# The start-up stage of an adapter and attention kernel, rebuilt around half-width key and query parts

**Trace summary.** How to read it: one execution, slowest core, us unless ns; L and a number is a source line. 1 busy time by engine, 2 the same in 40 slices (tenths; PEclk the granted TensorE clock), 3 DMA queues, 4 the chain that set the end, 5 groups by cost and what they waited for, 6 DMA issues and landing times. The chain is left out here.

```text
span 958.2 us, 20699 instructions
## 1 busy us (share of the span) xinstructions
PE 890.0 (93%) x6472; PEld 659.6 (69%) x6472; DVE 703.1 (73%) x1901; ACT 703.9 (73%) x1667; POOL 702.8 (73%) x407
## 2 busy tenths in 40 slices
PE   3746889999999999999999999999999999999987
PEld 1425565777777776787777776787777777677765
DVE  4645787878778787878778787888778787675742
ACT  2435888978788787978788787978788787867641
POOL 1417997889788886978688886979788887885700
PEclk7877999999999999999999999999999999999998
DMA  5299969876897769776897769776897669765300
GB/s 158 79 263 335 293 221 256 241 237 200 254 290 206 230 210 255 238 238 198 249 291 209 231 208 270 228 238 200 245 267 214 220 195 274 238 192 166 100 12 11
DMA packets 147950, 207.41 MB, mean 216 GB/s; under 512 B 14385, under 2 KB 62322, under 8 KB 147842
## 3 DMA queue, kind: packets, MB, share of 16 engines
q1 hardware_dynamic: 145474, 204.12, 71.9%
q10 hardware_dynamic: 2368, 1.97, 0.8%
HBM read 185.05 MB, written 20.99 MB: 215 GB/s over the span
## 5 line engine op out<-in xcount | busy, mean ns | idle before, releaser
L492 POOL TENSOR_TENSOR bias_s<-mask_f,bias_s 128x1024 f32<-128x1024 f32 x256 | 601.2, 2372 | 132.5 <-DMA bias_s<-in_bias 132.2
L1371 DVE CUSTOM_DVE_ANT_0 bias_s<-sc,bias_s 128x512 f32<-128x512 f32 x512 | 347.6, 684 | 175.7 <-PE sc L823 165.3
L996 ACT ACTIVATE bias_s<-bias_s,mx 128x512 f32<-128x512 f32 x512 | 371.2, 725 | 91.4 <-DVE mx L1371 89.3
L830 PE MATMUL tp<-ident,bias_s 128*128 128x128 f32 x2048 | 311.5, 275 | 6.4 <-ACT pT L1002 3.4
L830 PEld LDWEIGHTS tp<-ident,bias_s 128*128 128x128 f32 x2048 | 252.1, 142 | 88.9 <-issue 15.0
L1002 ACT COPY pT<-tp 128x512 f32<-128x512 f32 x335 | 194.9, 582 | 100.6 <-PE tp L830 98.1
L823 PE MATMUL sc<-stk,stq 128*128 128x512 bf16 x512 | 196.4, 384 | 24.9 <-DVE mx L1371 14.2
L752 PE MATMUL la<-w_s,act_s 128*128 128x256 f32 x512 | 128.2, 380 | 0.2 <-DVE act_s L1328 0.2
L788 PE MATMUL pv<-pT,v_all 128*32 128x256 f32 x2048 | 124.3, 383 | 0.0
L1378 DVE COPY pT<-tp 128x512 f32<-128x512 f32 x177 | 121.1, 684 | 3.7 <-PE tp L830 3.6
L737 PE MATMUL lc<-hT,w_s 128*128 128x256 f32 x464 | 121.2, 385 | 2.5 <-ACT hT L951 1.9
(11 more groups left out here) (175 smaller groups left out, 797.1 us busy)
## 6 DMA issues: line engine op xcount, KB each, us to landing
bias_s<-in_bias SPq DMA_DIRECT2D x256, 512.0 KB, 4.6
stk<-k_parts SPq DMA_DIRECT2D x128, 96.0 KB, 3.9
stq<-q_parts SPq DMA_DIRECT2D x126, 96.0 KB, 4.1
k_parts<-kb SPq DMA_DIRECT2D x32, 192.0 KB, 2.3
q_parts<-qb SPq DMA_DIRECT2D x30, 192.0 KB, 2.4
xT<-in_x_t SPq DMA_DIRECT2D x8, 512.0 KB, 7.2
k_parts<-kb SPq DMA_DIRECT2D x32, 128.0 KB, 2.3
stk<-k_parts SPq DMA_DIRECT2D x64, 64.0 KB, 4.3
```

Source lines behind the costliest of these rows:

```text
L492: pool.tensor_tensor(tile, mask_f[:, :, :], tile, ALU.subtract).then_inc(s["masked"], 1)
L830: last = pe.transpose(tp[n % 2][:, kt * P:(kt + 1) * P], bias_s[:, n // 2 % NB, n % 2, kt * P:(kt + 1) * P], ident[:, :])
L996: act.activation(tile, tile, ACT.Exp, bias=mx[:, t:t + 1], scale=-1.0, accum_out=sums[:, j, head_of(hh):head_of(hh) + 1]).then_inc(s["prob ...
L1371: dve.tensor_tensor_reduce(out=tile, in0=sc[t % 2][:, :], in1=tile, scale=1.0, scalar=BIG, op0=ALU.add, op1=ALU.min, accum_out=mx[:, t:t + ...
```

**Timings so far.**

| | us |
|---|---|
| time, median of 3 runs | 959.73 |
| the profiled execution's own time | 960.01 |
| its span | 958.2 |
| PE busy in the span | 890.0 |
| DVE / ACT / POOL busy | 703.1 / 703.9 / 702.8 |
| PE busy in the first 60 us | 28.62 |
| PE busy from 60 to 85 us | 15.16 |
| PE busy from 85 to 110 us | 21.48 |
| PE busy from 300 to 900 us | 592.91 |

**Task.**

```python
# L0: adapter with one expert per batch element      x: (8, 512, 256)
hidden = gelu(x @ down_W.T + down_b)                       # A = 64
expert_out = hidden @ expert_W[idx].T + expert_b[idx]
hidden = where(valid, expert_out, hidden) + domain_emb[idx]
x = layernorm(hidden @ up_W.T + up_b + x) * ln_gamma + ln_beta
# L1: modulated attention and feed-forward           H = 16 heads of 16, F = 1024
scale, shift = split(silu(sin_emb(timestep)) @ W_ada + b_ada)
x = ln(x) * (1 + scale) + shift
q, k, v = x @ Wq + bq, x @ Wk + bk, x @ Wv + bv
scores = q @ k.T / 4 + attention_bias                      # bias: (8, 16, 512, 512), 128 MB
probs = softmax(where(mask, -inf, scores))
x = x + (probs @ v) @ Wo + bo
x = x + gelu2((ln(x) * g2 + beta2) @ W1 + b1) @ W2 + b2
```

**Patch.** The modulation rows of batch element 0 are made by PE on all 128 partitions (`first_embedding`, `first_modulation`) instead of being stored to DRAM and broadcast back; the rows of the other elements still go that way. The experts of batches 1 to 7 are formed by POOL instead of DVE. The setup on DVE is reordered, and the turning angles come ahead of the first expert. Keys and queries of the first stage are made, split and stored by halves of 8 heads (256 columns) in six PSUM banks, the first halves of both chunks first. The mask and four bias tiles are loaded ahead of the modulation store, heads 0 and 1 are masked ahead of the loop, and the later loads of the first stage stand in another order. The adapter's down projection of batch 1 moves behind the values.

```diff
-        ada_r = pt0[0:B, 2688:3200]
+        ada_r = pt0[:, 2688:3200]
...
+        emb0 = pT[1][:, 0, 1, :].rearrange("p (j n) -> p j n", j=2)
...
+        def early_bank(what, m):
+            return {("k0", 0): lb, ("k1", 0): sc[1], ("q0", 0): tp[0],
+                    ("k0", 1): la, ("k1", 1): sc[0], ("q0", 1): pv}[what, m]
...
-        k_out = [sem(f"k_out{m}") for m in range(2)]
+        k_out = [[sem(f"k_out{e}{m}") for m in range(2)] for e in range(2)]
+        q0_out = sem("q0_out")
...
+            def store_early_keys(c, m):
+                if m == 0:
+                    sp.wait_ge(s["half_lo"], c + 1)
+                else:
+                    sp.wait_ge(s["d_k"], c + 1)
+                cols = slice(m * CH, (m + 1) * CH)
+                sp.dma_start(k_d[c, m, 0:3].rearrange("n p t -> p n t"), kb[c][:, :, cols]).then_inc(k_out[c % 2][m], 16)
+                sp.dma_start(k_d[c, m, 3:5].rearrange("n p t -> p n t"), kb[c][:, 0:2, cols]).then_inc(k_out[c % 2][m], 16)
...
                 sp.wait_ge(s["q_out"], 32 * (i + 1))
+                if i == 0:
+                    sp.wait_ge(q0_out, 16)
...
-                            (ada_r, b_ada.to_broadcast([B, 2 * D]))])
+                            (ada_r, b_ada.to_broadcast([P, 2 * D]))])
...
             load_xt(1)
+            load_mask(0)
+            for n in range(4):
+                load_bias(n)
             sp.wait_ge(s["emb_ready"], 1)
             load("emb_out", [(emb_d, emb_s)])
-            sp.wait_ge(s["emb_out"], 16)
-            load_mod(0)
-            load("b2_in", [(b2_r[:, :], b2.to_broadcast([P, D]))])
-            load_mask(0)
-            load_bias(0)
-            load_bias(1)
-            store_keys(0)
+            store_early_keys(0, 0)
+            store_early_keys(1, 0)
             load_half_keys(0, 0, 0)
-            store_keys(1)
             load_half_keys(0, 0, 1)
             load_x(2)
-            load_bias(2)
+            store_early_keys(0, 1)
+            store_early_keys(1, 1)
+            load_keys(0, 1)
             load_queries(0, 1)
-            load_keys(0, 1)
             load_mod(1)
-            load_bias(3)
-            load_queries(0, 2)
-            load_keys(0, 2)
             load_bias(4)
             load_bias(5)
-            load("wo_in", [(wo_s[:, :, :], wo.rearrange("(c p) n -> p c n", p=P))])
+            load_keys(0, 2)
+            load_queries(0, 2)
+            load("b2_in", [(b2_r[:, :], b2.to_broadcast([P, D]))])
             load_bias(6)
             load_bias(7)
+            load("wo_in", [(wo_s[:, :, :], wo.rearrange("(c p) n -> p c n", p=P))])
             load("ffn_w_in", [(w1_s[:, :, :], w1.rearrange("(c p) n -> p c n", p=P)),
                              (w2_s[:, :, :], w2.rearrange("(c p) n -> p c n", p=P))])
...
+            def effective(b0, b1):
...
+                pool.wait_ge(s["experts_in"], 16 * n)
+                pool.wait_ge(s["eff0"], 1)
+                link(pool.tensor_tensor(ew_all[:, b0:b1, 0:A + 1], ew_all[:, b0:b1, 0:A + 1], okb, ALU.mult))
+                link(pool.tensor_tensor(ew_fin[:, b0:b1, :], ident[0:A, 0:A].unsqueeze(1).to_broadcast([A, n, A]),
+                                        badb, ALU.mult))
+                pool.tensor_tensor(ew_t[0:A, b0:b1, A], ew_all[:, b0:b1, A], ew_all[:, b0:b1, A + 1], ALU.add
+                                   ).then_inc(s["eff"], 1)
+                pool.tensor_tensor(ew_fin[:, b0:b1, :], ew_fin[:, b0:b1, :], ew_all[:, b0:b1, 0:A], ALU.add
+                                   ).then_inc(s["eff"], 1)
             inverse0(0)
             inverse0(1)
+            effective(1, B)
+            convert_mask(0)
             inverse1(0)
             inverse1(1)
-            convert_mask(0)
+            mask_head(0, 0)
+            mask_head(0, 1)
             residual(0)
             residual(1)
...
+            def first_embedding():
+                pe.wait_ge(s["ada_in"], 32)
+                pe.wait_ge(s["emb0_ready"], 1)
+                for j in range(2):
+                    last = pe.matmul(lb[:, :], emb0[:, j, :], w_ada_s[:, j, :], start=(j == 0), stop=(j == 1))
+                last.then_inc(s["emb0_sum"], 1)
...
                 pe.wait_ge(s["ada_in"], 32)
-                pe.wait_ge(s["silu_ready"], 1)
+                pe.wait_ge(s["emb0_ready"], 1)
...
+            def early_parts(m):
+                for what, w, c in (("k0", wk_s, 0), ("k1", wk_s, 1), ("q0", wq_s, 0)):
+                    if m == 0 and what == "k0":
+                        pe.wait_ge(s["k_w_in"], 16)
+                        pe.wait_ge(s["a_xt1"], 1)
+                        pe.wait_ge(s["folded"], 2)
+                    if m == 0 and what == "k1":
+                        pe.wait_ge(s["a_xt1"], 2)
+                    if m == 0 and what == "q0":
+                        pe.wait_ge(s["scaled"], 1)
+                        pe.wait_ge(s["emb_ready"], 1)
+                    for ct in range(CT):
+                        last = pe.matmul(early_bank(what, m)[:, 0:CH], w[:, ct, m * P:(m + 1) * P],
+                                         xT1[c][:, ct, :], start=(ct == 0), stop=(ct == CT - 1))
+                    if m == 0:
+                        last.then_inc(s["half_p"], 1)
+                    else:
+                        last.then_inc(s["p_q" if what == "q0" else "p_k"], 1)
...
-            pe.wait_ge(s["eff"], 1)
+            first_embedding()
+            embedding()
+            pe.wait_ge(s["eff"], 2)
             turn_experts(1, B, "turned")
-            embedding()
             pe.wait_ge(s["spread"], 1)
             fold_expert(1, tp[1], 1)
             for b in range(2, 4):
                 fold_expert(b, sc[1], b % 2)
+            pe.wait_ge(s["mod_in"], 1)
             for b in range(4, 6):
                 fold_expert(b, lb, b % 2)
             for b in range(6, 8):
                 last = fold_expert(b, lc, b % 2)
             last.then_inc(s["fold_sum"], 1)
-            pe.wait_ge(s["folded"], 2)
-            adapter_down(1, 0)
-            adapter_down(1, 1)
             turn_rows(0)
             turn_rows(1)
-            pe.wait_ge(s["k_w_in"], 16)
-            pe.wait_ge(s["a_xt1"], 1)
-            keys(0, 0)
-            keys(0, 1)
-            pe.wait_ge(s["a_xt1"], 2)
-            keys(1, 0)
-            keys(1, 1)
-            pe.wait_ge(s["scaled"], 1)
-            pe.wait_ge(s["emb_ready"], 1)
-            queries(0, 0)
-            queries(0, 1)
+            early_parts(0)
+            early_parts(1)
             pe.wait_ge(s["v_w_in"], 48)
             values(0, 0)
             values(0, 1)
+            adapter_down(1, 0)
+            adapter_down(1, 1)
             pe.wait_ge(s["d_k"], 2)
             pe.wait_ge(s["d_q"], 1)
             pe.wait_ge(s["d_v"], 1)
...
+            def early_part(what, m, part):
+                bank = early_bank(what, m)[:, 0:CH]
+                dst = (qb if what == "q0" else kb[int(what[1])])[:, part, m * CH:(m + 1) * CH]
+                u = ("k0", "k1", "q0").index(what) + 1
+                if part == 0:
...
+                    if m == 0:
+                        act.wait_ge(s["half_p"], u)
+                        act.activation(dst, bank, ACT.Identity, bias=bias).then_inc(s["half_hi"], 1)
...
+                elif m == 0:
+                    act.wait_ge(s["half_rest"], u)
+                    act.copy(dst, bank).then_inc(s["half_mid"], 1)
...
-            adapter_gelu(1)
-            act.activation(sm[:, 13, :], sm[:, 12, :], ACT.Exp, scale=-1.0)
             copy_rows(0)
             copy_rows(1)
-            keys(0, 0)
-            keys(0, 1)
-            keys(1, 0)
-            queries(0, 0)
-            keys(1, 1)
-            queries(0, 1)
+            early_part("k0", 0, 0)
+            early_part("k1", 0, 0)
+            early_part("k0", 0, 1)
+            early_part("q0", 0, 0)
+            early_part("k1", 0, 1)
+            early_part("k0", 1, 0)
+            early_part("q0", 0, 1)
+            early_part("k1", 1, 0)
+            early_part("k0", 1, 1)
+            act.wait_ge(s["half_lo"], 3)
+            act.dma_start(q_d[0, 0].rearrange("n p t -> p n t"), qb[:, :, 0:CH]).then_inc(q0_out, 16)
+            early_part("q0", 1, 0)
+            early_part("k1", 1, 1)
+            early_part("q0", 1, 1)
             act.wait_ge(s["d_q"], 1)
-            for m in range(2):
-                act.dma_start(q_d[0, m].rearrange("n p t -> p n t"), qb[:, :, m * CH:(m + 1) * CH]
-                              ).then_inc(s["q_out"], 16)
-            act.wait_ge(s["q_out"], 32)
+            for n in (slice(0, 2), slice(2, 3)):
+                act.dma_start(q_d[0, 1, n].rearrange("n p t -> p n t"), qb[:, n, CH:2 * CH]).then_inc(s["q_out"], 16)
+            act.wait_ge(q0_out, 16)
             for row, parts, _ in RUNS:
                 act.dma_start(stq[row:row + parts * HD, 0:GH, :], q_rows[0, 0, 0:parts * HD, 0:GH, :]
                               ).then_inc(stq_in[0], 16)
```

(145 more changed lines are left out.)

**Outcome.** The kernel now needs 1.2% less time.

The changed kernel took 948.41 us (median of 5 executions, 946.62 to 954.04), against 959.91 us before (5 executions, 959.16 to 962.28): a ratio of 0.988, 95% interval 0.9854 to 0.9906, or 11.5 us less. The profiled execution is the slowest of the five, 954.04 us with a span of 952.3; the other four lie between 946.62 and 948.86. Its rows are read with that in mind, and rows of other executions of the same first stage stand beside them.

What follows compares the result with a forecast made beforehand. The prediction took PE to pace the loop, so an earlier start moves the end. A first score 9 us earlier plus 4 us from two tiles loaded early made 13 us: 946.5 us, 8 times in 10 between 937 and 954.

Steps and rivals of the forecast that it cites:

- PE paces the loop, so an earlier entry moves the end: Main loop: PE busy 592.91 of 600 us, so an earlier start moves the end unless lost before PE is full.
- The rows some 7 us earlier, because the broadcast and the experts leave DVE, and the key chain 5 to 6: First stage on DVE: normed rows some 7 us earlier; part goes back, so the key chain begins about 5 to 6 earlier.
- Halving gives 4 us more: First-stage key stores: first stores leave after half the work, only first halves precede the loads; 4 us more.
- The first query load may take back one: ACT's queue before the first score: the first query load hangs there and may take back one us.
- The first score near 49.5 us, 9 us earlier: Entry to the loop: the first score starts near 49.5 us instead of 58.58, 9 us earlier.
- Two tiles loaded early are worth 4 us: Loop's first slots: two more bias tiles loaded early (1 MB, about 3.4 us) shorten the waits; given 4 us.
- The rival: Loop's start: transfers pace it, early scores wait longer, key group 2 and tiles 6 and 7 come later; 963 us, slower 0.04.

**Why the prediction was nearly right, and where it was off.**

The prediction was 946.5 us (937 to 954), and 948.41 was measured: 11.5 us less than before where 13 were forecast. The main cause of the gain is that the computing of the first stage runs earlier, and with it all stores and loads that hang on it. With all of the change but the order of the loads the kernel took 950.89 us, 10.1 less than the 960.96 before in the same runs. With that order alone, in the kernel before, it took 959.6 us, and the ratio of 0.9981 (0.996 to 1.0002) is hardly a gain.

What makes the computing earlier is shown in part. In the kernel before, DVE waited 2.98 us for PE's sum of the modulation rows, and their store to DRAM was issued at 31.55 us:

```profile
30.53 0.68 DVE L1085 TENSOR_TENSOR pT<-tp,pT 8x512 f32<-8x512 f32 x1 [2.98 <-PE tp L614]
...
31.55 0.32 SPq L323 DMA_DIRECT2D emb_rows<-pT  x1
```

In the changed kernel with only batch 0's rows put back on the store and the broadcast, that store was issued at 23.43 us, 8.1 us earlier: this much comes with the experts on POOL and the other reordering, which were not tried separately. The other part is that the rows come from PE at once and skip the queue. With the rows put back the kernel took 955.22 us, so 5.7 of the 11.8 us gained in those runs went (961.33 before, and 949.55 for the changed kernel with three small activations added on ACT, which moved its first score by under 1 us). That price holds with the bias tiles loaded ahead, which delay the round trip: from the store of the rows to the modulation it took 10.5 us (23.43 to 33.94), and 4.9 in the kernel before (31.55 to 36.47), where DVE's wait for the broadcast was 1.02 us. By an estimate from these rows, a store at 23.43 us and 4.9 us behind it would give a modulation at about 28.3 us, 0.4 to 1.0 us later than the 27.3 to 27.9 us of the five other runs that keep PE's rows. So the rows from PE are worth 5.7 us where bulk loads stand ahead; that they would be without these loads is not shown.

Point by point:

- *PE paces the loop, so an earlier entry moves the end.* Right: PE was busy 593.18 of 600 us from 300 to 900 us, and the difference between the two traces stays between 6.2 and 6.5 us from slot 48 to the last slot.
- *The rows some 7 us earlier, because the broadcast and the experts leave DVE, and the key chain 5 to 6.* Somewhat low, and the broadcast can't have given much of it, as DVE had waited 1.02 us for it. Modulation began at 28.20 instead of 36.47 us. The key chain, from ACT's first key part on, began 6.3 us earlier in the profiled execution, in which PE ran that stretch at about half its clock, and 9.0 us earlier (33.80 for 42.80) at full clock in the run that differs only in feed-forward weights loaded later, in the loop.
- *Halving gives 4 us more.* Too high. From the key chain to the first score it took 15.8 us before, 15.4 with full-width parts put back into the changed kernel, and 13.3 with halves at full clock. With full width alone put back the kernel took 950.35 us, 0.8 us above the changed kernel with the three added activations in the same runs, which is inside the intervals.
- *The first query load may take back one.* It is what releases the first score in the profiled execution; how much it takes was not isolated.
- *The first score near 49.5 us, 9 us earlier.* The terms add up to 8 to 9. It came at 51.49 us in the profiled execution, 7.1 us earlier, and at 47.0 to 47.2, 11.4 to 11.6 us earlier, in three runs with the same halves.
- *Two tiles loaded early are worth 4 us.* This is the step that failed in size. In the profiled pair it does look like 4 us: the lead grows from 7.1 us at slot 0 to 11.1 at slot 15. But it falls to 6.3 at slot 48. POOL can't mask head 8 before its tile lands, behind the same weights, keys and queries in one queue. The order alone put the masks of tiles 4/5 4.4 us earlier, those of tiles 8/9 1.5 us earlier, and the end 1.4 us earlier (959.6 for 960.96). In the changed kernel the order is worth 2.6 us by medians whose runs overlap (950.89 without it, 948.3 for the changed kernel with ACT's second GELU put ahead of the first query load, which hardly delayed that load).
- *The rival: the transfers pace the loop's start, and early scores only wait longer.* The mechanism is there: in the profiled pair those 4 us were lost again. It did not take the rest, because the transfers themselves had been moved: the masks of tiles 8/9 began 7.4 us earlier in the profiled execution (82.80 for 90.16) and 12.2 us earlier (77.98) in a run at full clock there. Nor do these tiles alone decide: with the feed-forward weights loaded later they came another 4.8 us earlier (73.20), POOL then waited 3.67 us for a later tile, and the time, 947.65 us, hardly moved.

So the sum came out near in part by luck, by two errors against each other: the head start of the computing was worth about 10 us (960.96 less 950.89) where 9 were forecast, though less of it came from the halves, and the order of the loads 1.4 to 2.6 where 4 were forecast.

**What to carry to other kernels.**

Do not credit a load's head start at the first consumer that waits for it: follow the same queue to the last wait that a fuller pipeline can't make up (here tiles 8 and 9 and the POOL work behind them), and count what is earlier there. A small round trip through DRAM costs more once bulk loads are put ahead of it (10.5 us here against 4.9): make the value on chip before the bulk is moved up. Where executions of one kernel spread by more than the difference in question, as the first stage did here, read it from several profiles of the same stage.

**What the runs showed of the hardware.**

TensorE's clock differed between executions of the same first stage. Here are windows of the changed kernel's profiled execution, then of a run of the changed kernel with only the feed-forward weights loaded later, in the loop, whose first stage is the same. A row gives the stretch, its length, the busy time of PE, its weight loads, DVE, ACT and POOL, the granted clock, the share of the DMA engines and the GB/s:

```profile
24.00:28.50 4.50, 2.44 (x14) 1.13 (x13) 4.16 (x15) 1.06 (x2) 4.06 (x7) 1.00 0.96 342
28.50:39.00 10.50, 9.77 (x30) 7.01 (x29) 4.46 (x12) 3.99 (x9) 10.42 (x8) 0.54 0.04 14
```

```profile
24.00:28.50 4.50, 2.83 (x16) 1.44 (x15) 4.18 (x15) 1.06 (x2) 4.01 (x8) 1.00 0.94 342
28.50:39.00 10.50, 9.37 (x46) 7.29 (x45) 7.20 (x19) 6.95 (x17) 10.50 (x7) 1.00 0.24 68
```

The granted clock was 0.54 of full speed from 28.5 to 39 us in the one, so mostly the lower of its two levels (1.2 GHz), and 1.00, the upper (2.4 GHz), in the other. Ahead of it PE had been busy 2.44 us of 4.5 in the one and 2.83 in the other. The first key matmuls then took 2.05 us for four against 1.10:

```profile
34.39 2.05 PE L680 MATMUL lb<-xT,wk_s 128*128 128x256 f32 x4 [0.73 <-ACT xT L915]
```

```profile
32.66 1.10 PE L681 MATMUL lb<-xT,wk_s 128*128 128x256 f32 x4 [0.86 <-ACT xT L916]
...
33.80 0.47 ACT L954 ACTIVATE kb<-lb,vec 128x256 bf16<-128x256 f32 x1 [0.76 <-PE lb L681]
...
47.10 0.58 PE L880 MATMUL sc<-stk,stq 128*128 128x512 bf16 x1 [5.43 <-DMA stq<-q_parts]
```

The first score came at 47.10 us there and at 51.49 in the other, and these executions took 947.74 and 954.04 us. That the clock is the whole of the 6.3 us was not shown.

Transfers issued from ACT's queue left ahead of activations that stand before them in the program. With three small activations put ahead of the first query load, its transfers were issued at 42.53 and 42.89 us, while those activations ran until 45.74. So work put before a transfer on that engine did not make it wait. A sequencer pushes an engine's instructions into a queue, in which they wait, and reads on, says the Trainium skill (Perfetto Trace Analysis, "Sequencer Loop"). The trace agrees: the transfer at 42.53 us left ahead of a table load for the second activation, at 42.73.
